# Gathering rotary angles by an indirect DMA, and moving two pieces of a cross-attention block

### What does this kernel compute?

```python
def _L0_xattn_ref(query, key, value, position_ids, src_mask, Wq, Wk, Wv, Wo):
    q = (query @ Wq).reshape(nb, q_len, 32, 128).transpose(0, 2, 1, 3)
    k = (key @ Wk).reshape(nb, q_len, 8, 128).transpose(0, 2, 1, 3)
    v = (value @ Wv).reshape(nb, q_len, 8, 128).transpose(0, 2, 1, 3)
    cos_t, sin_t = _rope_tables(512, 128, 10000.0)
    cos = cos_t[position_ids][:, None]
    sin = sin_t[position_ids][:, None]
    q = q * cos + _rotate_half(q) * sin
    k = k * cos + _rotate_half(k) * sin
    k, v = jnp.repeat(k, 4, axis=1), jnp.repeat(v, 4, axis=1)
    scores = jnp.einsum('bhqd,bhkd->bhqk', q, k) / jnp.sqrt(128.)
    scores = jnp.where(src_mask[:, None] == 0, -1e9, scores)
    x = jnp.einsum('bhqk,bhkd->bhqd', jax.nn.softmax(scores), v)
    return x.transpose(0, 2, 1, 3).reshape(nb, q_len, 4096) @ Wo

x = _layernorm(x + _L0_attn_ref(x, ...))
x = _layernorm(x + _L0_xattn_ref(x, ctx, ctx, pos, mask, ...))
x = _layernorm(x + _L0_ffn_ref(x, ...))
```

### Which lines change?

1. The positions are loaded as one column (one number on each partition) with unit q of group 1, instead of as a broadcast row with unit q of group 5, and the 256 KB rotary table is no longer loaded. VectorE works out a row number from each position in group 2; GpSimd gathers the rows of the table by an indirect DMA, and scales them into `cos`, `sin`, `cos_q`, `sin_q`. The one-hot tiles, the four products of TensorE in group 5 and six copies of ScalarE go, and with them one turn of the three projection banks.
2. ScalarE's copy of the second turned cross query (`qx_turned(1)`) stands behind the first of the four exponentials of the first scores, instead of behind all four.
3. TensorE multiplies the second half of the unit `vx` 1 after the turn of x, instead of before it.
4. In group 7 the context's high and low part are made one step earlier in ScalarE's and VectorE's order.

```diff
-ANGLES_GROUP, MASK_GROUP, CONTEXT_GROUP = 5, 6, 7
+POSITIONS_GROUP, MASK_GROUP, CONTEXT_GROUP = 2, 6, 7
...
-JOBS.insert(JOBS.index(("q", ANGLES_GROUP + 1)), ("angles", 0))
...
-                if (kind, g) == ("q", ANGLES_GROUP):
-                    sp.dma_start(pos_i[:, :], pos.partition_broadcast(P)).then_inc(pos_in, 16)
-                    sp.dma_start(table[:, :, :], rope_table).then_inc(table_in, 16)
+                    sp.dma_start(pos_i[:, :], pos.unsqueeze(1)).then_inc(pos_in, 16)
...
+            pool.wait_ge(rows_done, 1)
+            nc.gpsimd.indirect_dma_start(angles[:, :], None, rope_table.rearrange("p c a -> (p c) a"),
+                                         bass.IndirectOffsetOnAxis(ap=row_i[:, 0:1], axis=0)).then_inc(angles_in, 16)
+            pool.wait_ge(angles_in, 16)
+
+            for c_dst, s_dst, scale in ((cos, sin, SM_SCALE), (cos_q, sin_q, 1.0)):
+                nc.gpsimd.tensor_scalar(c_dst[:, :], angles[:, 0:64], scale, None, ALU.mult).then_inc(angles_done, 1)
+                for half, sign in enumerate((-scale, scale)):
+                    nc.gpsimd.tensor_scalar(s_dst[:, half, :], angles[:, 64:128], sign, None, ALU.mult)\
+                        .then_inc(angles_done, 1)
...
-                if g == ANGLES_GROUP:
-
-                    act.wait_ge(angles_done, 1)
-                    angles = bank_of(("angles", 0))
...
-                    nc.scalar.activation(cos[:, :], angles[:, 0:64], ACT.Copy, scale=SM_SCALE)
-                    nc.scalar.activation(sin[:, 0, :], angles[:, 64:128], ACT.Copy, scale=-SM_SCALE)
...
-            def exps(i):
+            def exps(i, between=lambda: None):
                 act.wait_ge(max_done, i + 1)
                 for h in range(GROUP):
+                    if h == 1:
+                        between()
                     last = nc.scalar.activation(pb[i % 2][:, h, :], pb[i % 2][:, h, :], ACT.Exp,
...
             for i in range(GROUPS):
-                if i >= 1:
+                if i == 1 or i >= 3:
                     qx_turned(i - 1)
                 up_to(2 * HI_PLAN[i])
                 if i >= 2:
                     probs_turned(i - 2)
                 if i == 4:
                     copy_turned(kx_t[:, 4:8, :], ("kx", 1))
-                if i >= 1:
+                if i == 1:
+
+                    exps(0, lambda: qx_turned(1))
+                elif i >= 2:
                     exps(i - 1)
...
-            def look_up_angles():
+            def rows_of_table():
 
                 dve.wait_ge(pos_in, 16)
                 link(nc.vector.tensor_scalar(pos_wrap[:, :], pos_i[:, :], 0.0, float(POSITIONS), ALU.is_lt, ALU.mult))
                 link(nc.vector.tensor_tensor(pos_f[:, :], pos_i[:, :], pos_wrap[:, :], ALU.add))
                 link(nc.vector.tensor_scalar(pos_f[:, :], pos_f[:, :], 0.0, float(POSITIONS - 1), ALU.max, ALU.min))
-                dve.wait_ge(consts_in, 16)
-                for c in range(4):
-                    last = nc.vector.tensor_scalar(onehot[:, c, :], pos_f[:, :], iota[:, c:c + 1], None, ALU.is_equal)
-                last.then_inc(onehot_done, 1)
+
+                for c in range(1, 4):
+                    link(nc.vector.tensor_scalar(past[:, c:c + 1], pos_f[:, :], float(P * c), float(1 - 4 * P),
+                                                 ALU.is_ge, ALU.mult))
+                link(nc.vector.tensor_scalar(past[:, 0:1], pos_f[:, :], 4.0, None, ALU.mult))
+                link(nc.vector.tensor_reduce(pos_f[:, :], past[:, :], AX.X, ALU.add))
+                nc.vector.tensor_copy(row_i[:, :], pos_f[:, :]).then_inc(rows_done, 1)
...
+                if g == POSITIONS_GROUP:
+                    rows_of_table()
...
-                    pe.wait_ge(onehot_done, 1)
-                    pe.wait_ge(table_in, 16)
-                    pe.wait_ge(bank_free(("angles", 0)), JOB["angles", 0] // PROJ_BANKS)
-                    for c in range(4):
-                        last = nc.tensor.matmul(bank_of(("angles", 0))[:, 0:P], onehot[:, c, :], table[:, c, :],
-                                                start=(c == 0), stop=(c == 3))
-                    last.then_inc(angles_done, 1)
...
-            project(("vx", 1), ctx_parts)
+            project(("vx", 1), ctx_parts, 0)
...
             turn_x(1)
+            project(("vx", 1), ctx_parts, 1)
```

More of the change, by code:

```diff
@@ L224, in build @@
     scales = sb("scales", [P, 3])
-    pos_i = sb("pos_i", [P, SEQ], INT32)
+    pos_i = sb("pos_i", [P, 1], INT32)
+    pos_f = sb("pos_f", [P, 1])
+    pos_wrap = sb("pos_wrap", [P, 1])
+    past = sb("past", [P, 4])
+    row_i = sb("row_i", [P, 1], INT32)
     diff_i = sb("diff_i", [P, SEQ], INT32)
@@ L228, in build @@
     mask_i = sb("mask_i", [P, SEQ], INT32)
-    table = sb("table", [P, 4, P])
+    angles = sb("angles", [P, P])
     sq_sums = sb("sq_sums", [P, GROUPS])
@@ L255, in build @@
     mid_lo = [sb(f"mid_lo{n}", [P, KC, SEQ], FP32R, over=o) for n, o in enumerate(("y_lo0", "vx", "z"))]
-    pos_f = sb("pos_f", [P, SEQ], over="cosed")
-    pos_wrap = sb("pos_wrap", [P, SEQ], over="sined")
-    onehot = sb("onehot", [P, 4, SEQ], over="vx")
     mask_tmp = sb("mask_tmp", [P, SEQ], over="kx_t")
     assert place_at[0] <= nc.sbuf_usable_end, place_at[0]
-    ident, iota = cst[:, 0:P], cst[:, P:P + 4]
+    ident = cst[:, 0:P]
     acc = nc.alloc_psum_tensor("acc", [P, DIM], FP32)
@@ L273, in build @@
     x_in, ctx_in, res_in, pos_in, mask_in = (sem(n) for n in ("x_in", "ctx_in", "res_in", "pos_in", "mask_in"))
-    consts_in, table_in, norm_w_in, scales_in = (sem(n) for n in ("consts_in", "table_in", "norm_w_in", "scales_in"))
+    consts_in, norm_w_in, scales_in = (sem(n) for n in ("consts_in", "norm_w_in", "scales_in"))
     raw_in = [sem(f"raw_in{s}") for s in range(RING)]
@@ L299, in build @@
     yx_full_done = sem("yx_full_done")
-    onehot_done = sem("onehot_done")
+    rows_done = sem("rows_done")
+    angles_in = sem("angles_in")
     angles_done = sem("angles_done")
@@ L515, in _ @@
                 silu(v_sb, ("v", g))
+                if g == CONTEXT_GROUP:
+                    act.wait_ge(ctx_in, 16)
+                    nc.scalar.activation(ctx_hi[:, :, :], ctx_raw[:, :, :], ACT.Copy).then_inc(ctx_hi_done, 1)
                 ahead(("gate", g))
@@ L819, in _ @@
                 ahead(("gate", g))
-                if g == ANGLES_GROUP:
-                    look_up_angles()
+                if g == POSITIONS_GROUP:
+                    rows_of_table()
+                if g == CONTEXT_GROUP:
+                    dve.wait_ge(ctx_hi_done, 1)
+                    nc.vector.tensor_tensor(ctx_lo[:, :, :], ctx_raw[:, :, :], ctx_hi[:, :, :].bitcast(FP32),
+                                            ALU.subtract).then_inc(ctx_lo_done, 1)
                 dve.wait_ge(scores_done, g + 1)
@@ L832, in _ @@
                     cap_of_mask()
[L833 to L836, removed]
             def rope_products(name, between=lambda: None):
@@ L841, in rope_products @@
                 wait_used(dve, name)
-                wait_out_of_bank(dve, ("angles", 0))
+                dve.wait_ge(angles_done, 6)
                 if r >= 1:
```

### What did one profiled run look like?

One profiled execution on the slowest core, in us unless ns is written; L12 is line 12 of the kernel. 1 busy time (PEld: TensorE's weight loads), 2 busy tenths in 40 slices (PEclk: granted clock), 3 DMA queues, 4 the chain that ended last, 5 costly groups with the idle time before them and its releaser, 6 DMA issues.

```text
span 274.1 us, 3502 instructions; the slowest of 8 cores (270.3 to 274.1 us)
## 1 busy us (share of the span) xinstructions
PE 256.7 (94%) x1221; PEld 199.7 (73%) x1221; DVE 220.5 (80%) x298; ACT 194.9 (71%) x339; POOL 0.4 (0%) x5
## 2 busy tenths in 40 slices
PE   5759699999999999999999999989999999999991
PEld 3327588888888888888888865757776778568981
DVE  2016499897997979979996787999899995699955
ACT  6735779594985949769796677377987535879630
POOL 0000000000000000000000000000000000000000
PEclk9797899999999999999999999999999999999997
DMA  5999999999999999999999969967477567373001
GB/s 69 313 309 313 350 340 340 350 350 335 344 341 317 350 335 345 331 323 344 330 325 304 318 191 342 314 243 239 139 257 282 220 249 260 106 292 129 2 0 38
DMA packets 12689, 73.19 MB, mean 267 GB/s; under 512 B 1664, under 2 KB 2304, under 8 KB 4736
## 3 DMA queue, kind: packets, MB, share of 16 engines
q1 hardware_dynamic: 12672, 72.97, 79.5%
HBM read 72.70 MB, written 0.26 MB: 266 GB/s over the span
## 4 chain that ended last, share of the span: by engine, by line
PE 76%; DVE 8%; DMA 7%; ACT 4%; SPq 3%; issue 2%; DVEq 0%; ACTq 0%
PE proj L1033 44%; PE acc L1033 15%; DMA raw<-weights 7%; PE turned_ps L1122 7%; DVE w_lo L670 3%; PE y_ps L1156 3%; SPq L381 3%; PE scores_ps L1144 2%; ACT w_hi L425 2%; PE scores_ps L1228 2%; PE y_ps L1243 2%; ACT pb L580 1%; DVE neg_max L906 1%; DVE x_res L950 1%; DVE pb L912 1%
## 5 line engine op out<-in xcount | busy, mean ns | idle before, releaser
L670 DVE TENSOR_TENSOR w_lo<-raw,w_hi 128x1024 fp32r<-128x1024 f32 (+2 forms) x120 | 138.8, 1202 | 21.6 <-ACT w_hi L425 21.6
L425 ACT ACTIVATE w_hi<-raw 128x1024 fp32r<-128x1024 f32 (+2 forms) x120 | 118.2, 1042 | 8.6 <-DMA raw<-weights 7.9
L1033 PE MATMUL proj<-w_hi,x_hi 128*128 128x512 f32 (+1 forms) x172 | 73.9, 430 | 3.3 <-DVE w_lo L670 3.0
L1033 PE MATMUL proj<-w_lo,x_hi 128*128 128x512 f32 (+1 forms) x172 | 67.8, 394 | 0.0
L1033 PE MATMUL proj<-w_hi,x_lo 128*128 128x512 f32 (+1 forms) x172 | 53.7, 394 | 0.0
L1033 PEld LDWEIGHTS proj<-w_hi,x_hi 128*128 128x128 f32 x172 | 33.0, 192 | 10.8 <-DVE w_lo L670 3.7
L1033 PEld LDWEIGHTS proj<-w_hi,x_lo 128*128 128x128 f32 x172 | 32.7, 191 | 7.2
L1033 PEld LDWEIGHTS proj<-w_lo,x_hi 128*128 128x128 f32 x172 | 33.0, 192 | 6.6 <-issue 1.4
L580 ACT ACTIVATE pb<-pb,neg_max 128x128 f32<-128x128 f32 x32 | 12.5, 392 | 10.1 <-DVE neg_max L906 10.1
L451 ACT ACTIVATE squares<-y_ps 128x512 f32<-128x512 f32 x8 | 4.8, 599 | 15.8 <-PE y_ps L1156 15.7
L1033 PE MATMUL proj<-raw,x_raw 128*128 128x512 f32 x24 | 12.2, 665 | 3.8 <-DMA raw<-weights 3.5
(11 more groups left out here) (160 smaller groups left out, 357.1 us busy)
## 6 DMA issues: line engine op xcount, KB each, us to landing
raw<-weights SPq DMA_DIRECT2D x56, 1024.0 KB, 10.4
raw<-ffn_weights SPq DMA_DIRECT2D x6, 1024.0 KB, 5.7
raw<-weights SPq DMA_DIRECT2D x8, 256.0 KB, 7.8
raw<-weights SPq DMA_DIRECT2D x4, 512.0 KB, 12.5
raw<-ffn_weights SPq DMA_DIRECT2D x2, 704.0 KB, 4.7
raw<-ffn_weights SPq DMA_DIRECT2D x1, 768.0 KB, 4.5
x_raw<-x_t SPq DMA_DIRECT2D x1, 256.0 KB, 2.9
table<-rope_table SPq DMA_DIRECT2D x1, 256.0 KB, 11.8
```

The costliest lines, as they stand in the source:

```text
L425: nc.scalar.activation(dst, src, ACT.Copy).then_inc(hi_done, 1)
L670: nc.vector.tensor_tensor(slot_rows(w_lo, n, rows), src, slot_rows(w_hi, n, rows).bitcast(FP32), ALU.subtract).then_inc(lo_done, 1)
L1033: ins = nc.tensor.matmul(bank, left, right, start=(first and m == 0), stop=(last and m == len(high + low) - 1))
```

### How long did it take before?

| what | value |
|---|---|
| time, median of 3 runs | 278.09 us (277.23 to 295.25) |
| profiled execution, its own time | 275.91 us |
| its span (slowest core) | 274.1 us (cores 270.3 to 274.1) |
| TensorE matmul busy | 256.7 us (94%) |
| VectorE busy | 220.5 us (80%) |
| ScalarE busy | 194.9 us (71%) |
| GpSimd busy | 0.4 us |
| DMA | 73.19 MB, mean 267 GB/s (313 in the second of 40 slices) |
| chain that ended last, by engine | PE 76%, DVE 8%, DMA 7%, ACT 4%, SPq 3% |

### What was predicted before the run?

Past its start the kernel was taken to be bound by TensorE. The terms -0.89 - 0.30 + 0.2 summed to about -1.0 us, giving a forecast of 277.0 us, range 274.9 to 278.9.

### Did it help?

The edit saved 0.94% of the run time.

The changed kernel took 274.98 us (median; 274.26 at the least) against 277.86 us before. The ratio is 0.9906, 95% interval 0.9882 to 0.9930, which is 2.6 us less on 277.9 (2.0 to 3.3). The profiled executions took 275.91 us before and 274.85 us after, only 1.1 us apart: the one before was quicker than any timed execution of that kernel (277.23 us at the least), so the pair of profiles shows less than the times do.

The account below looks back on a forecast made before the run.

Parts of the forecast that it names:

- Weights arrive ahead of TensorE: From 31.6 us on, TensorE's chain runs almost unbroken through matrix products, with weights arriving ahead of them.
- removing the rest of the look-up: The old look-up apart from its four table products lay beside the chain, so removing it returns nothing.
- The four table products: Group 5: four products (eight passes) on TensorE's chain disappear, taking off 0.89 us.
- Half a values' unit behind the turn of x: Before the first cross query's products: the 0.30 us gap is covered; vector work may start a few tenths earlier.
- The second query's copy between the exponentials: Before the second cross scores: the 0.72 us gap closes but moves behind the scores, so nothing is counted.
- The row arithmetic on VectorE in group 2: About nine small vector steps near 0.2 us each, before group 2's probabilities; no wait expected, as VectorE idled 0.60 us.
- The load of positions in the start: Start: 128 four-byte rows and one more issue beside the 18.24 us chain of weight transfers may cost 0.2 us.
- The slower way: Start: tiny rows delay the first weights by 3.3 us, giving about 280.2 us; slower by over 2% had chance 0.04.

### Why was the prediction right on the path and short on the gain?

**The main cause.** The change made the kernel faster by 2.6 us (ratio 0.9906) where about 1.0 was forecast. What the forecast lacked is the weight stream. In groups 5 to 7 of the first attention some cores run out of weights, and the kernel's time is that of its slowest core. The change takes 320 KB of loads (the rotary table and the broadcast positions) out of that stretch, and makes the context's parts before the work that late weights hold up. With those loads and the old place of the context put back into the changed kernel, and all else left as changed, it took 275.69 us against 273.88 us on the same chip, ratios to before of 0.9985 (0.9972 to 0.9998) and 0.9932 (0.9910 to 0.9954): some 1.5 us of the 1.9 us gain on that chip go. That the two together carry most of the gain there is shown.

How they share it is less sure. The loads alone, put back, gave 275.15 us on that chip (0.9954, 0.9934 to 0.9975), whose interval overlaps that of the changed kernel; the traces are clearer, as ScalarE's waits for weights on the eight cores come to 48.5 to 51.8 us in the three profiles with the loads put back, and to 4.7 and 9.4 us in the two without them on the same two chips. The context's old place alone gave 274.18 us (0.9938) on another chip where the kernel before took the same 276.13 us, which is no difference that shows. So the loads make the weights late, and the context's place seems to add some 0.9 us to what a core without weights pays.

Two other things went with the look-up: ScalarE's wait for the table products in group 5 (1.6 to 3.0 us on every core before) and its six small copies. They stayed out when the loads and the context's old place were put back, so together with the products and the two moves they are within the 0.4 us (0.1 to 0.8) that was left of the gain.

**"Weights arrive ahead of TensorE", and removing the rest of the look-up "returns nothing": wrong.** This is the step that failed. It was read from the slowest core of one profile, which never lacked weights. In the same profile core 1 had ScalarE wait 10.8 us for weights between 95 and 160 us, and from the scores of group 2 to the first cross scores it took 114.0 us where undisturbed cores took 111.9. The bytes per group could have warned of it. Five units of 1.05 MB in a group of 16.87 us are 311 GB/s. The extra loads of groups 5 to 7 (positions, table, mask, context and rows of x, about 0.92 MB over three groups) bring that to 329, an estimate from the bytes. The DMA engines were at 98 to 100% of their time at 329 to 342 GB/s there, core by core over the two 20 us stretches from 95 to 135 us, so next to nothing was to spare. Without the table and the broadcast positions the estimate is 322. That the measured 274.98 us still lies in the range, 0.1 us above its low edge of 274.9, is luck: the range wasn't made for this gain.

**The four table products, 0.89 us taken off TensorE's path: right as a length, but likely not paid out on every core.** On cores that had their weights, the stretch from the scores of group 2 to the first cross scores fell from 111.9 us to 111.0 with the gather and the context's places changed but the query copy and the values' unit left as before. A core that waits for weights seems to get little of it: with the loads and the old context place back, the products were still gone, yet only 0.4 us of gain remained in the time, and the longest core took 114.6 us for that stretch, no less than the 114.0 before.

**Half a values' unit behind the turn of x, to cover a gap of 0.30 us: undersized.** The gap went, and the shortest core gained 0.5 us (111.9 to 111.4 with only the half values' unit and the query copy moved, 111.0 to 110.5 on top of the gather). The 0.30 us was the idle time of the products; TensorE's weight load ahead of the same products had stood idle for 0.51 us before, as long as what was gained:

```profile
166.94 0.30 PEld L1033 LDWEIGHTS proj<-raw,x_raw 128*128 128x128 f32 x2 [0.51 <-issue]
```

In time these two moves alone gave 277.06 us against 277.81, ratio 0.9971 (0.9950 to 0.9993), too wide an interval for a closer measure.

**The second query's copy between the exponentials, worth nothing because the gap only moves: right.** The 0.72 us gap before the second cross scores became one of 0.77 us before the turn of the first probabilities, which needs all four exponentials. With the copy put back behind all four the kernel took 274.81 us, against 274.98.

**The row arithmetic on VectorE in group 2, no wait: right.** Nine steps took 64.54 to 66.20 us on VectorE, and TensorE's chain runs on there without a wait.

**The load of positions in the start, 0.2 us lost: not found.** No row or run shows this cost. With the positions loaded in group 5 the kernel took 274.97 us. The start differs by about 4 us between the cores of one execution in any case (59.5 to 63.4 us to the scores of group 2 before, 59.8 to 63.8 after), which would hide so small a cost.

**The slower way**, the positions' tiny rows holding up the first weights by 3.3 us, did not come about: loading them in group 5 instead gave 274.97 us, the same time.

What is not settled: how the 2.6 us split between loads and context, since these were put back only on chips where the kernel before took 276.13 us, and on the one where the whole gain was measured it was 1.9 us. In the one pair of profiles of the first comparison ScalarE's waits for weights did not fall (33.0 us before, 32.7 after, on eight cores); what fell there is TensorE's own waits, from 3.1 to 0.7 us, with the 1.9 us for the context's low part gone. Open too is how much of the 0.89 us a core without weights keeps, since the kernel before has no trace from the chips where the loads were put back.

### What carries over to other kernels?

Before work beside the chain is called free, look at every core, not at the slowest one alone: compare one fixed stretch of the program over all cores, and ask ScalarE and VectorE, not TensorE, how long they waited for weights. A DMA share of 99% doesn't tell which cores lack weights, since cores that waited for none show it as well; the waits do. But where the share is that high and the weight stream only just keeps up, every byte that isn't a weight is a candidate for the path, and a shorter TensorE path alone can turn into waiting. Work that later stages need and that doesn't depend on the late weights belongs ahead of the work that does, in the order of an engine that waits for weights; here that seems to be worth some 0.9 us.

### What did the runs show of the hardware that was not expected?

- The kernel before took 277.81 us on one chip and 276.13 us on each of two others. The change gained 2.6 us in the first comparison, where the kernel before took 277.86 us, and 1.9 us on one of the two chips with 276.13.
- Neighbouring cores did not share the lack of weights evenly. In the profile before, ScalarE's waits for weights between 95 and 160 us were 0 and 10.8 us on cores 0 and 1, 7.6 and 1.8 on 2 and 3, 7.1 and 1.0 on 4 and 5, 0 and 4.7 on 6 and 7.
- The indirect DMA of 128 rows of 512 bytes held GpSimd's issue for 1.16 us and landed after 7.4 us, in a stretch where the DMA engines were busy for 98% of the time (66.5 to 74 us). GpSimd's scalings of 128x64 elements showed 0.36 to 1.2 us, on a view that is rough for that engine, where ScalarE's first copy of that size took 0.225 us before. They end near 79 us, and no engine waits for them (core 1 of the changed kernel):

```profile
66.50 1.16 POOL L415 DMA_INDIRECT angles<-rope_table,row_i  x1 [65.44 <-DVE row_i L798]
73.99 0.48 POOL L420 TENSOR_SCALAR cos<-angles 128x64 f32<-128x64 f32 x1 [6.34 <-DMA angles<-rope_table,row_i]
```
